# Patch rows added onto x by indirect accumulating DMAs instead of selection matmuls

## The edit

The patch rows of a batch are stored to a table in DRAM (one for each batch). For each tile of 128 tokens GpSimd issues an indirect DMA that reads one table row for each partition and adds it onto x where x lies in SBUF. The index is laid out with one column for each tile. The first product runs three halves ahead in three PSUM banks, all x has its own buffer, the low part of the transposed x1 is made by TensorE (minus the high part, added in PSUM) and a copy of ScalarE, and the residual is one fused operation. The index chain is rewritten: lengths come in 128 partitions by 64 columns, two matmuls give the ends, 16 matmuls the counts. The tokens are in another order in the tiles.

```diff
+            def store_dp(b):
+                wait(act, "dpf_done", b + 1)
+                act.dma_start(tables[b], dp_f[:, b, :]).then_inc(tabled[b], 16)
...
+            def low2(i):
+                wait(act, "lo2_mm", i + 1)
+                A.copy(x1t_lo[:, i % 2], t2_ps[i % 2][:]).then_inc(s["lo2"], 1)
...
+            for i in range(H):
+                high2(i)
+                if i + 2 < H:
+                    root1(i + 2)
+                root2(i)
+                if i % 2 == 0 and i // 2 + 2 < B:
+                    ctx_squares(i // 2 + 2)
+                    ctx_root(i // 2 + 2)
+                low2(i)
+                if i + XR < H:
+                    high1(i + XR)
+                if i % 2 == 1 and i // 2 + 2 < B:
+                    store_dp(i // 2 + 2)
...
+            def residual(i):
+                wait(dve, "a_done", i + 1)
+                dve.wait_ge(gathered[i], 32)
+                wait(dve, "s1_done", i + 1)
+
+                wait(dve, "t2_done", i - XR + 1)
+                wait(dve, "x1b_done", i - XR + 1)
+                for j in (0, 1):
+                    last = V.scalar_tensor_tensor(out=x1_sb[:, i % XR, j, :], in0=a_ps[i % AHEAD][:, j, :],
+                                                  scalar=s1[:, i, j:j + 1], in1=x_sb[:, i, j, :],
+                                                  op0=ALU.mult, op1=ALU.add)
+                last.then_inc(s["x1_done"], 1)
...
-            def residual(i, q, h):
-
-                wait(dve, "g_done", i + 1)
-                wait(dve, "tx_done", i + 1)
-                V.tensor_tensor(x1_sb[:, q, h], g_ps[:], t_sb[:, h], ALU.add).then_inc(s["x1_done"], 1)
-
-            def low2(i, h):
-                wait(dve, "hi2", i + 1)
-                V.tensor_tensor(x1t_lo[:, h], t2_ps[:], x1t_hi[:, h].bitcast(F32), ALU.subtract).then_inc(s["lo2"], 1)
...
-            def make_pick(b, q):
-
-                wait(dve, "plug_mm", b + 1)
-                wait(dve, "g_done", 2 * b - 2)
-                V.tensor_scalar(pick[:, q].rearrange("p j t -> p (j t)"), plug_ps[:], q_index, None,
-                                ALU.is_equal).then_inc(s["pick_done"], 1)
...
+            for i in range(H):
+                if i + 1 < H:
+                    residual(i + 1)
+                    sums2(i + 1)
+                if i + 3 < H:
+                    sums1(i + 3)
+                if i % 2 == 0 and i // 2 + 2 < B:
+                    scale_ctx(i // 2 + 2)
+                if i + 2 < H:
+                    recip1(i + 2)
+                if i % 2 == 1 and i // 2 + 2 < B:
+                    dp_bias(i // 2 + 2)
+                recip2(i)
+                if i > 0:
+                    finish(i - 1)
...
+            def gather(i):
+
+                wait(pool, "row_ready", 1)
+                wait(pool, "stats1", i + 1)
+                pool.wait_ge(tabled[i // 2], 16)
+                for j in (0, 1):
+                    c = 2 * i + j
+                    G.indirect_dma_start(out=x_sb[:, i, j, :], out_offset=None, in_=tables[i // 2],
+                                         in_offset=bass.IndirectOffsetOnAxis(ap=row_of[:, c:c + 1], axis=0),
+                                         compute_op=ALU.add).then_inc(gathered[i], 16)
...
-            def add_x(i, q, h):
-                wait(pool, "t_done", i + 1)
-                G.tensor_tensor(t_sb[:, h], t_sb[:, h], x_sb[:, q, h], ALU.add).then_inc(s["tx_done"], 1)
-
-            def dp_low(b, q):
-                wait(pool, "dph_done", b + 1)
-                G.tensor_tensor(dp_lo[:, q, :], dp_f[:], dp_hi[:, q, :].bitcast(F32), ALU.subtract).then_inc(s["dpl_done"], 1)
...
+            for i in range(H):
+                if i + 2 < H:
+                    gather(i + 2)
+                if i + 1 < H:
+                    add_bias(i + 1)
+                if i + XR < H:
+                    low1(i + XR)
...
-            def gather(i, b, q, h):
-
-                if h == 0:
-                    wait(pe, "pick_done", b + 1)
-                    wait(pe, "dpl_done", b + 1)
-                wait(pe, "x1_done", i)
-                for j in (0, 1):
-                    for part in (dp_hi, dp_lo):
-                        last = T.matmul(g_ps[:, j, :], pick[:, q, 2 * h + j, :], part[:, q, :], start=part is dp_hi,
-                                        stop=part is dp_lo)
-                last.then_inc(s["g_done"], 1)
...
+            def low2(i):
+                wait(pe, "hi2", i + 1)
+                T.matmul(t2_ps[i % 2][:].rearrange("p a b -> p (a b)"), neg_ident[:],
+                         x1t_hi[:, i % 2].rearrange("p a b -> p (a b)"), start=False, stop=True,
+                         skip_group_check=True).then_inc(s["lo2_mm"], 1)
...
+            T.matmul(ends_ps, not_later[:], lens_f[:].rearrange("p (b c) -> p c b", b=B), start=True, stop=False)
+            T.matmul(ends_ps, ones[:], upto[:].rearrange("p (b c) -> p c b", b=B), start=False, stop=True
+                     ).then_inc(s["ends"], 1)
...
+            for i in range(H):
+                if i == 1:
+                    pe.wait_ge(s["w2_split"], 1)
+                    pe.wait_ge(s["flag_set"], 1)
+                transpose2(i)
+                if i + AHEAD < H:
+                    attend(i + AHEAD)
+                low2(i)
+                if i % 2 == 1 and i // 2 + 2 < B:
+                    decay(i // 2 + 2)
+                if i > 0:
+                    ffn(i - 1)
+            ffn(H - 1, by_tile=True)
```

More of the change, by code:

```diff
@@ L91, in build_gated_depool_ffn @@
         blo = sb("blo", [P, PT * B], BF16)
[L92 to L101, removed]
+        iota_hi = sb("iota_hi", [P, HI, 4], BF16)
@@ L102, in build_gated_depool_ffn @@
+        hot_hi = sb("hot_hi", [P, 2 * PT, HI, 4], BF16)
+        hot_lo = sb("hot_lo", [P, 2 * PT, LO, 4], BF16)
+        bound = sb("bound", [P, 2, 4 * LO], F16)
+        inrow = sb("inrow", [P, B * LO], F16)
+        plug = sb("plug", [P, B * TPB])
+        row_of = sb("row_of", [P, B * TPB], I32)
+        most = sb("most", [P, 1])
         beyond = sb("beyond", [P, 1])
+        one = sb("one", [P, 1])
         flag = sb("flag", [1, 1], I32)
-        in_sb = sb("in_sb", [P, 2, 2, 4 * D])
-        x_sb = in_sb[:, :, :, 0:2 * D].rearrange("p q h (j d) -> p q h j d", j=2)
@@ L137, in build_gated_depool_ffn @@
         g_inv = sb("g_inv", [P, QT])
[L138 to L151, removed]
+        g_row = sb("g_row", [P, TPB], I32)
@@ L152, in build_gated_depool_ffn @@
+        a_ps = [ps(f"a_ps{n}", [P, 2, D]) for n in range(AHEAD)]
         b_ps = [ps(f"b_ps{n}", [P, 2, D]) for n in range(2)]
+        t2_ps = [ps(f"t2_ps{n}", [P, 4, P]) for n in range(2)]
         dp_ps = ps("dp_ps", [P, 2 * D])
[L154 to L160, removed]
@@ new lines, in _ @@
+            load_x(3)
+            for b in range(2, B):
+                load_ctx(b)
+                load_x(2 * b)
+                load_x(2 * b + 1)
+            for i in range(H - 1):
+                wait(sp, "out_done", i + 1)
+                sp.dma_start(out[i // 2, i % 2], out_sb[:, i].rearrange("p j d -> p (j d)")).then_inc(s["stored"], 16)
+            far_patches = load_flag(sp)
+            for j in (0, 1):
+                wait(sp, "out_done", H + j)
+                sp.dma_start(out[B - 1, 1, :, j * D:(j + 1) * D], out_sb[:, H - 1, j, :]).then_inc(s["stored"], 16)
@@ L254, in _ @@
+            sp.wait_ge(s["stored"], 16 * (H + 1))
+            with sp.If(far_patches > 0):
                 sp.sem_inc(g["stored"], 16)
@@ L326, in _, with ctx_squares @@
-            act.wait_ge(s["gain1"], 1)
-            for k in range(KB):
-                last = nc.scalar.activation(w1_g[:, k, :], w1_raw[:, k, :], ACT.Copy, scale=gain1[:, k:k + 1])
-            last.then_inc(s["w1_gained"], 1)
-            act.wait_ge(s["con_in"], 32)
-            ctx_squares(0, 0)
-            ctx_root(0, 0)
+            act.dma_start(msk[:], masks).then_inc(s["msk_in"], 16)
+            def ctx_squares(b):
+                act.wait_ge(ctx_in[b], 16)
+                A.activation(ctx_sq[:], ctx_sb[:, b % 4, :], ACT.Square, accum_out=c_ss[:, b:b + 1]
+                             ).then_inc(s["ctx_sqd"], 1)
@@ L376, in _ @@
-            step(0, 0, first=True)
-            with act.Fori(0, 3) as k:
-                step(2 * k + 1, 1)
-                step(2 * k + 2, 0)
-            step(7, 1, last=True)
-            step(8, 0, over=True)
-            with act.If(flagged(act)):
+            A.mul(w2_s[:], w2_raw, tg[:, 1:2]).then_inc(s["w2_scaled"], 1)
+            A.mul(b2_b, b2_b, tg[:, 1:2]).then_inc(s["b2_scaled"], 1)
+            store_dp(0)
+            root1(1)
+            high1(2)
+            ctx_squares(1)
@@ L384, in _ @@
+            far_patches = load_flag(act)
+            with act.If(far_patches > 0):
                 with act.Fori(0, B) as b:
@@ L478, in _ @@
-            V.memset(idle_w[:], 0.0).then_inc(s["idle_made"], 1)
-            V.memset(one[:], 1.0).then_inc(s["scanned"], 1)
```

(177 more changed lines are left out.)

740 lines of the change are left out of this document (264 added, 476 removed).

## What the kernel has to compute

```python
def _hnet_depool(h, h_patch_full, patch_lens):
    ...
    bidx = jnp.cumsum(patch_lens, axis=1) - 1
    boundary_mask = boundary_mask.at[jnp.arange(bsz)[:, None], bidx].set(1)
    ...
    plug = jnp.clip(jnp.cumsum(boundary_mask, axis=1) - 1, 0, plen - 1)
    depool_out = depool[jnp.arange(bsz)[:, None], plug]
    return depool_out + h
...
# h = rmsnorm(layernorm(x)) @ W_in.T + b_in, g_res folded into W_in
x = x + jnp.tanh(g_xattn[0]) * _L0_xattn_ref(_layernorm(x), ctx, mask, ...)
x = x + jnp.tanh(g_ffn[0]) * (_layernorm(x) @ W.T + b + (_layernorm(x) @ V_r) @ C.T)
```

## The kernel as it stood

| | |
|---|---|
| three runs | 97.56, 98.92, 136.68 us (median 98.92) |
| the profiled execution's own time | 98.51 us |
| its span | 96.7 us |
| mean granted TensorE clock | 0.986 |
| busy share PE, DVE, ACT, POOL | 89%, 84%, 53%, 70% |
| DMA | 16.01 MB, 45.9% of 16 engines' span |

### Its profile

The page is one execution under the profiler, slowest core; times in us unless marked ns, Lnnn a source line. Parts: engine busy times, 40 slices in busy tenths (PEclk is TensorE's granted clock), DMA queues, the critical chain, the costliest instruction groups (busy, mean ns, idle before and its releaser), DMA issues.

```text
span 96.7 us, 2147 instructions
## 1 busy us (share of the span) xinstructions
PE 86.0 (89%) x625; PEld 74.9 (77%) x625; DVE 80.9 (84%) x189; ACT 51.4 (53%) x135; POOL 67.3 (70%) x62
## 2 busy tenths in 40 slices
PE   5889999969975989999999999999999999999700
PEld 1156796548755969999998998999899899998600
DVE  1849613989998799999999999999999999999800
ACT  1429750014577843975697397569739747433000
POOL 6400000053689999999999999999999999985000
PEclk9999999999999999999999999999999999999995
DMA  2999800004560083547828655682874211211540
GB/s 56 375 396 417 347 0 0 0 0 144 188 202 19 19 307 136 200 159 274 269 105 282 224 203 195 239 300 98 320 200 166 108 49 59 108 41 74 202 136 2
DMA packets 6552, 16.01 MB, mean 165 GB/s; under 512 B 744, under 2 KB 1256, under 8 KB 6544
## 3 DMA queue, kind: packets, MB, share of 16 engines
q1 hardware_dynamic: 6112, 15.44, 44.1%
q10 hardware_dynamic: 432, 0.47, 1.5%
HBM read 11.71 MB, written 4.19 MB: 164 GB/s over the span
## 4 chain that ended last, share of the span: by engine, by line
PE 71%; DVE 14%; issue 4%; POOL 3%; DMA 2%; ACT 1%; DVEq 0%
PE b_ps L761 20%; PE a_ps L761 20%; PE t_ps L753 6%; PE g_ps L791 6%; PE t_ps L845 4%; PE dp_ps L813 4%; DVE plug_x L532 3%; DVE ends L483 2%; PE b_ps L744 2%; PE b_ps L825 2%; DMA lens<-in_mask 2%; DVE u_sb L461 2%; PE a_ps L840 2%; PE plug_ps L820 2%; POOL w_lo L720 1%
## 5 line engine op out<-in xcount | busy, mean ns | idle before, releaser
L702 POOL TENSOR_TENSOR t_sb<-t_sb,in_sb 128x512 f32<-128x512 f32 x15 | 20.6, 1375 | 2.6 <-ACT t_sb L301 2.5
L691 POOL TENSOR_TENSOR out_sb<-x_sb,second_sb 128x512 f32<-128x512 f32 x16 | 20.7, 1295 | 0.9 <-DVE x_sb L429 0.9
L706 POOL TENSOR_TENSOR dp_lo<-dp_f,dp_hi 128x256 fp32r<-128x256 f32 x8 | 5.9, 734 | 17.0 <-ACT dp_hi L322 17.0
L761 PE MATMUL b_ps<-w_hi,x1t_hi 128*128 128x256 f32 x62 | 17.6, 284 | 0.0
L761 PE MATMUL b_ps<-w_lo,x1t_hi 128*128 128x256 f32 x62 | 17.5, 282 | 0.0
L761 PE MATMUL b_ps<-w_hi,x1t_lo 128*128 128x256 f32 x62 | 17.4, 281 | 0.0
L697 POOL TENSOR_TENSOR xt_lo<-in_sb,xt_hi 128x512 fp32r<-128x512 f32 x13 | 16.8, 1294 | 0.0
L761 PE MATMUL a_ps<-w_hi,xt_hi 128*128 128x256 f32 x52 | 16.4, 315 | 0.3 <-POOL xt_lo L697 0.3
L761 PE MATMUL a_ps<-w_hi,xt_lo 128*128 128x256 f32 x52 | 14.6, 282 | 0.0
L761 PE MATMUL a_ps<-w_lo,xt_hi 128*128 128x256 f32 x52 | 14.6, 281 | 0.0
L318 ACT CAST x1t_hi<-t_ps 128x512 fp32r<-128x512 f32 x16 | 9.4, 585 | 9.7 <-PE t_ps L753 9.7
(11 more groups left out here) (100 smaller groups left out, 193.0 us busy)
## 6 DMA issues: line engine op xcount, KB each, us to landing
in_sb<-in_x SPq DMA_DIRECT2D x16, 512.0 KB, 3.5
out_x<-out_sb SPq DMA_DIRECT2D x15, 256.0 KB, 2.0
ctx_sb<-in_ctx SPq DMA_DIRECT2D x8, 256.0 KB, 3.6
second_sb<-in_second SPq DMA_DIRECT2D x1, 640.0 KB, 5.6
first_sb<-in_first ACTq DMA_DIRECT2D x1, 258.0 KB, 2.8
out_x<-out_sb SPq DMA_DIRECT2D x2, 128.0 KB, 2.7
con<-in_consts ACTq DMA_DIRECT2D x1, 138.0 KB, 4.1
msk<-in_masks ACTq DMA_DIRECT2D x1, 66.0 KB, 4.7
```

The costliest lines, as they stand in the source:

```text
L691: G.tensor_tensor(out_sb[:, q, h], x1_sb[:, q, h], b2_b.unsqueeze(1).to_broadcast([P, 2, D]), ALU.add).then_inc(s["x1b_done"], 1)
L702: G.tensor_tensor(t_sb[:, h], t_sb[:, h], x_sb[:, q, h], ALU.add).then_inc(s["tx_done"], 1)
L706: G.tensor_tensor(dp_lo[:, q, :], dp_f[:], dp_hi[:, q, :].bitcast(F32), ALU.subtract).then_inc(s["dpl_done"], 1)
L761: last = T.matmul(bank, xs[:, k, :], ws[:, k, :], start=k == 0 and ws is wh and xs is xh, stop=k == KB - 1 and xs is xl)
```

## Timing with the edit

New time over old: 1.409, so slower.

The changed kernel takes 138.56 us (median of four runs, 137.42 to 139.28) against 99.18 us (median of four). The reading of 136.68 us of the kernel before was disturbed; without it the ratio is 1.409, with a 95% interval of 1.383 to 1.436. The span goes from 96.7 to 135.4 us, 38.7 us more.

The account below looks back on a forecast made before the run. The prediction took GpSimd to bound the changed loop at 4.6 us a half, with the table trip much the same: 98.9 - 2.7 (start) + 5.2 (loop) = 101.4 us, range 93 to 108.

Parts of the forecast that it names:

- TensorE and VectorE are relieved, so the loop may be faster: Loop: TensorE falls to 7.7 us a batch, 3.85 a half, alone giving 4.5 us; VectorE loses work and has room.
- GpSimd's sum: Loop: GpSimd carries 4.33 us a half, keeps 2.59 and issues two indirect DMAs, making 4.6 us a half.
- An indirect DMA costs GpSimd 1.0 us: Loop: each issue on GpSimd, bounded by 0.35 (plain issue) and 1.3 us (full pass), was taken as 1.0 us.
- break-even of 0.80 us: Loop: at 0.80 us for each indirect DMA on GpSimd, the change would break even with the kernel before.
- The trip through the table: Loop: bias add, 128 KB store, two issues, landing and VectorE work before the next bias add take over 9 us a batch.
- The loop costs +5.2 us: Loop: 0.4 us more a half, times 13 halves, adds 5.2 us.
- The start gains 2.7 us: Start: loses 2.4 us of index spreading, 2.0 of scan, 2.3 of counting; gains about 4: -2.7 us.
- store, issue and landing, about 4: Start: the patch rows' store, issue and landing add about 4 us to it.
- The strongest way to the other side: Loop: an issue costs 0.6 us or less and the table lands early; TensorE's 3.85 holds, kernel takes 94 us.

## Review

### Why the prediction was wrong

The main cause: GpSimd issues 32 indirect accumulating DMAs at 1.86 us from one to the next, 3.6 us a half. With its two tensor passes, 2.5 us together, it needs 6.10 us for a half, where TensorE, VectorE and GpSimd each had 4.2 us of work in the kernel before. With the waits for the stores of all later batches taken out of the gathers the kernel still took 136.2 us, with undisturbed halves of 6.10 us; with one of the two gathers of each half left out it took 122.8 us; with the gathers replaced by plain copies from ScalarE's queue it took 113.3 us, 25.3 us less than the changed kernel. The rest of the change costs time too: with plain copies and no waits for the tables of later batches the kernel took 111.5 us, 13.6 more than the kernel before beside it.

Of the 37 us between the forecast of 101.4 and the measured 138.6, some 20 are GpSimd's turn, 5 are waits inside the loop and 11 are the start.

- **TensorE and VectorE are relieved, so the loop may be faster.** The sum put TensorE at 3.85 us a half, from the products taken off and one pass added. That was right: in the last eight halves of the kernel with plain copies from one table TensorE was busy 3.9 us a half at a granted clock of 1.00. The gain could not show, because another engine had become the slower one. In the changed kernel's half from 83.64 to 89.74 us TensorE was busy 4.23 of 6.10 us and VectorE 3.43. The forecast of a slower kernel came from GpSimd's sum, and GpSimd is the engine that is now full.
- **An indirect DMA costs GpSimd 1.0 us.** This is the step that failed. It was taken between a plain issue of 0.35 and a pass of 1.3 us, with no row for it; both bounds were below the truth. It measured 1.86 us from one issue to the next. GpSimd's turn came to 6.10 us in place of the forecast 4.6, 1.5 us a half and 20 us over thirteen halves. The break-even of 0.80 us that the prediction worked out was sound, and the price lay above it even without the adding: with rows written in place of added the issue fell to 1.27 us and the kernel to 126.5 us.
- **The trip through the table gives much the same, over 9 us a batch.** In size it was some 3 us short: the loop with one gather a half took 10.3 us a batch, and the second issue adds 1.9. In kind it was half right. GpSimd waits 0.8 to 1.6 us for a store in five of the batches, and taking these waits out made the loop 4.4 us shorter (the kernel 2.4, as its start came out 2.1 us longer). It is the limit just behind: with one gather a half left out, the loop stopped at 10.3 us a batch, waiting for stores.
- **The loop costs +5.2 us.** It cost 30.9. GpSimd's turn alone, 6.10 against 4.14 us, gives 25.5; the other 5.4 are in the main waits for stores and one gather that landed late, near 60 us.
- **The start gains 2.7 us.** It lost 8.6 us by the third half's sum x1, and this is the second step that failed. The index itself is ready at 17.8 us, where the kernel before was still spreading it until 19.8, so that part of the sum was real. But the first store left at 15.3 us amid the loads of x, and the first gather could be issued at 21.45. The first sum starts at 27.8 instead of 22.8, when its gather has landed. VectorE makes the second weights only behind that sum, and GpSimd issues the third half's gather only behind their low part, at 34.99; its sum starts at 41.5 instead of 32.9. The price of an issue has little to do with it: with half of the gathers that sum started at 41.8, with the cheaper issue of rows written in place of added at 40.9. With plain copies, which left ScalarE's queue at 30.8 and did not stand in GpSimd's order, it started at 33.8. So the loss at the start is the landing of the first rows and the place of the gathers in the order of the engines. The prediction's "store, issue and landing, about 4" had no such order in it.
- **The strongest way to the other side, an issue of 0.6 us and an early table, gives 94 us.** The 94 is 98.9 less 4.5 for the loop; with the 2.7 us that the prediction itself gave the start it would have been 91.7. The runs speak against both. With plain copies and no waits for tables of later batches the kernel took 111.5 us, 13.6 above the one before beside it. Its loop ran at 4.55 us a half at the end, held by a ring of ScalarE (high part), GpSimd (low part) and TensorE (first product) of 4.45 us, and two early halves took 9.05 us at a granted clock of 0.67 and 7.93 us with the DMA engines 96% busy. Taking 3.85 for granted once the gathers are free overlooked this: the sum of one engine's work is a bound, not a pace.

What stays open: no run changed the ring of 4.45 us by itself, so that it would hold a kernel without gathers is read from one chain and not tested. Why a gather before 60 us took up to 9.7 us to land is read from its place and not tested. In the new order SP issues the output stores behind all loads; three loads and then the held-back stores were issued from 50 to 53 us, and from there the DMA engines were full (busy time of PE, PEld, DVE, ACT, POOL, then the clock, the DMA share and GB/s):

```profile
51.35:59.53 8.18, 5.33 (x27) 4.83 (x27) 0.00 (x1) 1.60 (x5) 5.70 (x5) 0.79 1.00 263
```

Their share is 1.00 here, against 0.44 from 60.48 to 126.25 us. The kernel with plain copies has a half of 7.66 us at the same place, with a share of 0.93.

### What to carry to other kernels

Before moving work onto an engine that is already full, write its turn as a sum with the new operation as the unknown, and get that price from a run of the operation in its exact form, adding included. A bracket from two other kinds of instruction is not a price. When the limiting engine is relieved, expect the next ring just behind: here 6.1, 5.1 and 4.5 us a half lay one under the other. A pass moved to an engine with time to spare gave nothing, because in that engine's order it stood behind an operation that ended only when the relieved engine had finished its pass.

### What the runs showed of the hardware

- An indirect DMA of 128 rows of 1 KB took 1.55 us of GpSimd with adding and 0.96 without, with 0.3 us more before the next one. The 32 records of the changed kernel lie between 1.545 and 1.70 us, whatever the other engines did. With adding it moved the same 4.20 MB in 4608 packets against 1536. The Trainium skill (DMA: Bandwidth & Descriptors, SWDGE vs HWDGE vs iDMA) says that a DMA which accumulates can only be issued from GpSimd, where a core computes the descriptors in software. No run tried another issuer for the adding; the time on GpSimd fits the second half of that rule.
- The Trainium skill (DMA: Bandwidth & Descriptors, SWDGE vs HWDGE vs iDMA) ties the issuer to what the transfer does: a plain one can go from ScalarE's queue, an accumulating or irregular one goes from GpSimd. For the plain ones the trace agrees: 32 copies with the same bytes, issued from ScalarE's queue, landed in 2.4 us and left GpSimd idle between its passes. The 3.9 us of the indirect DMA hold the 1.55 us of its issue.
- A VectorE operation stood still beside GpSimd. The scaling of the context rows, which reads two tiles in SBUF, took 0.48 us with GpSimd idle. In the five kernels with indirect DMAs it took 2.70 to 4.03 us in 14 cases: each began while GpSimd issued the last indirect DMA before its tensor passes or began the first pass, and each ended 0.28 to 0.30 us after the last of these passes. With plain copies the longest took 1.42 us. In the changed kernel it happened once (4.03 us, from 91.94), so it is not the main cause there; no run changed it by itself.
- TensorE's granted clock fell where it waited. It was 1.00 from 32.86 to 86.73 us in the kernel before, with TensorE busy 53.5 of 53.9 us. In the changed kernel it was 0.90 from 41.51 to 126.25 us, busy 60.0 of 84.7, and a first product of twelve matmuls took up to 2.9 us there against 1.43 in the kernel before. One row of busy time by stretch (PE, PEld, DVE, ACT, POOL, then the clock) has the clock at half:

```profile
28.00:34.99 6.99, 3.91 (x17) 3.54 (x18) 5.21 (x15) 3.01 (x8) 4.69 (x4) 0.50 0.31 55
```

Before this stretch TensorE had stood idle for 5.3 us until the first sum x1 was there, and 0.50 is the lower of its two levels, 1.2 of 2.4 GHz. In the loop the clock is a consequence in the main and not the cause: the half from 83.64 to 89.74 us ran at 1.00 and still took 6.10 us. It did lengthen single trips of the patch rows: the first product at 95.72 us took 2.92 us at 0.51, and 1.7 us at 1.00 in the kernel with plain copies from one table.
